# K and V evicted by one VectorE operation that adds their bias

## What was changed

VectorE evicts the whole bank, K and V, into `kv_row` with one addition of 512 columns, the bias being held in `bias_kv`. The bias is spread over the partitions once, by one matmul and one ScalarE copy in the first stage. The projection has six matmuls. ScalarE takes the squares from `kv_row` and copies no V. The next projection waits for the eviction only.

```diff
+                  ("wo", 0), ("q", 9), ("kvbias", 0), ("q", 10), ("scores", 0)] + ...      # act_order
+                ("wo", 0), ("kvbias", 0)] + [("q", t) for t in range(9, NT)] + ...         # pe_order
-        v = sb("v", [P, 2, D])
+        kv_row = sb("kv_row", [P, 2, 2 * D])
+        bias_kv = sb("bias_kv", [P, 2 * D])
...
-            def kv_copy(t):
-                act.wait_ge(kvp_ok, t + 1)
-                if t >= 2:
-                    act.wait_ge(kv_ok, t - 1)
-                act.activation(v[:, t % 2, :], ps[:, B_KV, D:2 * D], ACT.Copy)
+            def k_squares(t):
+                act.wait_ge(kvrow_ok, t + 1)
                 if t:
                     act.wait_ge(ss_ok, t)
-                act.activation(ksq[:, :], ps[:, B_KV, 0:D], ACT.Square, accum_out=ss[:, t:t + 1]).then_inc(ss_ok, 1)
+                act.activation(ksq[:, :], kv_row[:, t % 2, 0:D], ACT.Square, accum_out=ss[:, t:t + 1]).then_inc(ss_ok, 1)
...
+                elif c[0] == "kvbias":
+                    act.wait_ge(kvbias_ok, 1)
+                    act.activation(bias_kv[:, :], ps[:, B_KV, :], ACT.Copy).then_inc(bias_kv_ok, 1)
...
-            def project(o, cols, t):
-                mms = [(ones[:, :], bias_hl[:, cols])]
+            def project(o, cols, t, biased):
+                mms = [(ones[:, :], bias_hl[:, cols])] if biased else []
...
             def project_kv(t):
                 if t == 0:
                     pe.wait_ge(wlo_ok, 5)
-                    pe.wait_ge(marked_ok, NG)
+                    pe.wait_ge(bias_kv_ok, 1)
                 else:
-                    pe.wait_ge(kv_ok, t)
-                project(ps[:, B_KV, :], slice(D, 3 * D), t).then_inc(kvp_ok, 1)
+                    pe.wait_ge(kvrow_ok, t)
+                project(ps[:, B_KV, :], slice(D, 3 * D), t, False).then_inc(kvp_ok, 1)
...
+                elif c[0] == "kvbias":
+                    pe.wait_ge(marked_ok, NG)
+                    pe.matmul(ps[:, B_KV, :], ones[:, :], bias_hl[:, D:3 * D], start=True, stop=True).then_inc(kvbias_ok, 1)
...
             def keys_values(t):
                 c, s = tables(t)
-                kk, vv = ps[:, B_KV, 0:D], v[:, t % 2, :]
+                kk, vv = kv_row[:, t % 2, 0:D], kv_row[:, t % 2, D:2 * D]
                 pairs = kk[:, 0:ROT].rearrange("p (h two) -> p h two", two=2)
-                dve.wait_ge(ss_ok, t + 1)
+                dve.wait_ge(kvp_ok, t + 1)
+                if t == 0:
+                    dve.wait_ge(bias_kv_ok, 1)
+                else:
+                    dve.wait_ge(ss_ok, max(t - 1, 1))
+                dve.tensor_tensor(kv_row[:, t % 2, :], ps[:, B_KV, :], bias_kv[:, :], ALU.add).then_inc(kvrow_ok, 1)
+                dve.wait_ge(kvrow_ok, t + 1)
```

More of the change, by code:

```diff
@@ L132, in build @@
     act_order += [("q", 3), ("w", 3), ("q", 4), ("w", 4), ("q", 5), ("w", 1), ("q", 6), ("w", 2), ("q", 7), ("sd", 0), ("q", 8),
-                  ("wo", 0), ("q", 9), ("q", 10), ("scores", 0)] + [("q", t) for t in range(11, NT)] + [("kv", 0), ("silu", 0)]
+                  ("wo", 0), ("q", 9), ("kvbias", 0), ("q", 10), ("scores", 0)] + [("q", t) for t in range(11, NT)] + [("kv", 0), ("silu", 0)]
     pe_order = [("gate", 0), ("x", 0), ("logits", 0), ("x", 1), ("logits", 1), ("x", 2), ("logits", 2), ("x", 3), ("w", 0), ("key", 0),
@@ L136, in build @@
                 ("w", 3), ("q", 4), ("w", 4), ("q", 5), ("w", 1), ("q", 6), ("w", 2), ("q", 7), ("sd", 0), ("q", 8),
-                ("wo", 0)] + [("q", t) for t in range(9, NT)] + [("kv", 0), ("slots", 0), ("shared", 0)]
+                ("wo", 0), ("kvbias", 0)] + [("q", t) for t in range(9, NT)] + [("kv", 0), ("slots", 0), ("shared", 0)]
     pool_order = [("rstd", 0), ("rstd", 1), ("rstd", 2), ("rstd", 3), ("norm", 3), ("bias", 0), ("lo", 0, 0), ("lo", 0, 1), ("w", 0),
@@ L310, in build @@
         q_copied = sem("q_copied")
+        kvbias_ok = sem("kvbias_ok")
+        bias_kv_ok = sem("bias_kv_ok")
+        kvrow_ok = sem("kvrow_ok")
         kvp_ok = sem("kvp_ok")
@@ L684, in _ @@
                     q_copy(c[1])
+                elif c[0] == "kvbias":
+                    act.wait_ge(kvbias_ok, 1)
+                    act.activation(bias_kv[:, :], ps[:, B_KV, :], ACT.Copy).then_inc(bias_kv_ok, 1)
                 elif c[0] == "kv":
-                    kv_copy(c[1])
+                    k_squares(c[1])
             def gxT_copy(i):
@@ L729, in _ @@
                     if f[0] == "kv":
-                        kv_copy(f[1])
+                        k_squares(f[1])
                     elif f[0] == "hid":
@@ L781, in project_q @@
                 pe.wait_ge(lo_ok, 2 * (t // TG) + 2)
-                project(q_bank(t), slice(0, D), t).then_inc(q_ok, 1)
+                project(q_bank(t), slice(0, D), t, True).then_inc(q_ok, 1)
             def project_kv(t):
@@ L937, in shared_down @@
                     pe.wait_ge(shid_ok, 2 * NG)
-                    pe.wait_ge(kv_ok, NT)
+                    pe.wait_ge(kvrow_ok, NT)
                 if t >= 2:
```

## The program it belongs to

```python
QKV = jnp.einsum('bsd,ed->bse', X, W_in) + b_in
Q, K, V = jnp.split(QKV, 3, axis=-1)
Q = rope(Q, rot_dim)                              # rot_dim = 128
K = rope(K, rot_dim)
A = jnp.sum(feature_map(K) * V, axis=-2)          # feature_map: K over its norm
Y = A[:, None, :] * Q
Y = jnp.einsum('bsd,ed->bse', Y, W_out) + b_out
...
x = x + attention(layernorm(x)) + experts(layernorm(x))
```

## Baseline

| | us |
|---|---|
| median of three runs | 219.75 |
| the profiled execution | 219.48 |
| its span | 217.7 |
| TensorE (PE) busy | 184.8 (85%) |
| VectorE (DVE) busy | 150.6 (69%) |
| GpSimd (POOL) busy | 136.3 (63%) |
| ScalarE (ACT) busy | 97.0 (45%) |

### Its profile

One profiled execution on the slowest core, in us unless ns is written; L12 is line 12 of the kernel. 1 busy time (PEld: TensorE's weight loads), 2 busy tenths in 40 slices (PEclk: granted clock), 3 DMA queues, 4 the chain that ended last, 5 costly groups with the idle time before them and its releaser, 6 DMA issues. The chain is left out here.

```text
span 217.7 us, 4008 instructions
## 1 busy us (share of the span) xinstructions
PE 184.8 (85%) x1203; PEld 137.1 (63%) x1203; DVE 150.6 (69%) x452; ACT 97.0 (45%) x287; POOL 136.3 (63%) x125
## 2 busy tenths in 40 slices
PE   7999989369989989999899999998998399999000
PEld 7988879369755556555556565654564189999000
DVE  6867777999416467486657656958376875994994
ACT  2387588283534565355554435463537322222000
POOL 3369679864476778887768786788647740009900
PEclk9999999997999999999999999999999769999855
DMA  4999999996167899999998999899998459999255
GB/s 138 362 354 397 397 418 417 378 297 140 27 189 197 209 267 240 257 222 247 279 279 236 208 309 246 216 231 265 247 224 192 67 93 274 376 391 385 85 193 194
DMA packets 36733, 55.20 MB, mean 254 GB/s; under 512 B 5796, under 2 KB 28006, under 8 KB 36712
## 3 DMA queue, kind: packets, MB, share of 16 engines
q1 hardware_dynamic: 27328, 42.87, 59.1%
q0 software_dynamic: 6144, 9.44, 23.5%
q10 hardware_dynamic: 3240, 2.63, 3.7%
HBM read 37.36 MB, written 17.56 MB: 252 GB/s over the span
## 5 line engine op out<-in xcount | busy, mean ns | idle before, releaser
L586 POOL DMA_INDIRECT expert_sums<-eo,to_row x32 | 53.3, 1665 | 21.9 <-ACT eo L714 15.3
L954 PE MATMUL ps<-gu,gxT 128*64 128x192 f32 x256 | 27.9, 338 | 1.4 <-ACT gxT L692 1.1
L565 POOL DMA_INDIRECT gx<-token_rows,from_row x16 | 16.1, 1009 | 10.3 <-DVEq L1097 5.8
L769 PE MATMUL ps<-wT_hi,xT_lo 128*128 128x256 f32 (+1 forms) x64 | 22.2, 347 | 0.0
L769 PE MATMUL ps<-wT_hi,xT_hi 128*128 128x256 f32 (+1 forms) x64 | 22.1, 346 | 0.0
L769 PE MATMUL ps<-wT_lo,xT_hi 128*128 128x256 f32 (+1 forms) x64 | 22.1, 345 | 0.0
L987 PE MATMUL ps<-dn,hidT 96*64 96x256 f32 x128 | 21.3, 412 | 0.0
L954 PEld LDWEIGHTS ps<-gu,gxT 128*64 128x64 f32 x256 | 15.7, 136 | 7.9 <-issue 4.4
L714 ACT ACTIVATE eo<-ps 128x256 f32<-128x256 f32 x32 | 12.2, 382 | 18.0 <-PE ps L987 18.0
L769 PE MATMUL ps<-bias_hl,ones 128*128 128x256 f32 (+1 forms) x32 | 13.6, 424 | 6.9 <-ACT q L604 5.3
L610 ACT ACTIVATE v<-ps 128x256 f32<-128x256 f32 x16 | 6.1, 384 | 24.8 <-PE ps L769 24.8
(11 more groups left out here) (183 smaller groups left out, 518.4 us busy)
## 6 DMA issues: line engine op xcount, KB each, us to landing
gu<-_L_ffn_gate_up_proj_dram SPq DMA_DIRECT2D x64, 192.0 KB, 4.3
expert_sums<-zeros SPq DMA_DIRECT2D x10, 640.0 KB, 8.3
dn<-in_L_ffn_down_proj_dram SPq DMA_DIRECT2D x32, 192.0 KB, 4.3
x<-in_L_attn_X_dram SPq DMA_DIRECT2D x4, 512.0 KB, 6.0
token_rows<-q SPq DMA_DIRECT2D x4, 512.0 KB, 7.0
expert_sums<-q SPq DMA_DIRECT2D x4, 512.0 KB, 7.6
wT_hi<-expert_sums SPq DMA_DIRECT2D x8, 256.0 KB, 6.6
wT_lo<-expert_sums SPq DMA_DIRECT2D x8, 256.0 KB, 7.9
```

The source lines that it names most:

```text
L565: pool.indirect_dma_start(gx_row[i % GX], None, rows[:, :], bass.IndirectOffsetOnAxis(ap=from_row[:, i:i + 1], axis=0)).then_inc(gx_in[i % ...
L586: pool.indirect_dma_start(sums[:, :], bass.IndirectOffsetOnAxis(ap=to_row[:, i:i + 1], axis=0), eo[:, i % 4, :], None, compute_op=ALU.add) ...
L769: mm = pe.matmul(o, a, b, start=(m == 0), stop=(m == len(mms) - 1))
L954: mm = pe.matmul(ps[CAP * e:CAP * e + CAP, B_H, 0:2 * I], gxT[:, i % 2, kd, CAP * e:CAP * e + CAP], gu[:, i % NW, e, kd, :], start=(kd == ...
```

## Timing with the edit

The edit cost 0.66% of the run time.

The changed kernel takes 221.56 us (median of 20 runs, 219.75 to 224.03) against 220.61 us for the kernel before beside it (median of 20, 219.14 to 225.69). The ratio is 1.0066, with a 95% interval of 1.0038 to 1.0094: slower by 0.7%, about 1.4 us. A few executions of either kernel are in a slower state and the ratio leaves them out, so it gives more than the 0.95 us between the medians.

A forecast was written before the change was run, and what follows sets the result against it. The prediction took TensorE to set the pace in the expert loop: 219.75 - 3.75 (bias passes) - 1.5 (bank free sooner) + 1.25 (stalls passed on) = 215.75 us, with a range of 213.4 to 219.0 us.

The forecast's parts named there:

- The delay: ScalarE's later square and output copy in the expert loop, passed on through GpSimd's scatters with little slack: 1.25 us of stalls charged.
- The savings: On TensorE: 3.75 us for bias passes left out in the loop, and 1.5 us from the bank being free sooner.
- the bias pass costs 0.25 us a tile: Expert loop, TensorE: seven-pass K/V projection takes 1.80 to 1.90 us, six passes 1.60 us, so about 0.25 us per pass.
- 3.75 us come off the path: Expert loop: TensorE sets the pace, so fifteen tiles without the bias pass save 3.75 us.
- The bank is free sooner: Neighbouring projections: TensorE waits for one eviction, not all of keys_values; about 1.5 us of its 2.6 us wait returns.
- The size of the new operation: VectorE's eviction of 512 columns from PSUM takes 0.68 us, about 10 us in all.
- in time that it spent waiting: VectorE's added 10 us or so of evictions fall where it had waited, 16.7 us for the square before.
- its square ends some 0.3 us later: ScalarE loses a 0.38 us copy but waits 0.68 us for the eviction; square and expert-output copy end 0.3 us later.
- The way named as the strongest to the other side: ScalarE's copies and scatters set the pace; 0.3 us delay cancels 0.25 us saved: 220.5 us; slower by over 0.3%: 0.09.

## Afterwards

### Why the prediction was wrong

Forecast were 215.75 us and a gain of 4.0 us; measured was a loss of 0.66%, about 1.4 us (medians 221.56 against 220.61 us), outside the range of 213.4 to 219.0 us.

The main cause of the loss is an order. The eviction on VectorE stands between the projection and ScalarE's square of K, ScalarE works through its program in order, and the copy of the expert output behind the square became late by 15.2 us in sum (the time from the last matmul to the copy grew from 9.0 to 24.2 us over 32 passes). With the squares put behind that copy the changed kernel took 218.92 us, 0.9915 of the kernel before where it had been 1.0066: the order cost 3.3 us. With the 24 gathers behind the first eight left out, the same order changed nothing that shows (216.00 against 215.51 us), so the lateness costs its time only beside those gathers. That GpSimd passes it on, which scatters the copied output and with gathers needs at least 3.2 us a pass, fits this and is not shown by itself.

Forecast and measurement lie some 5.4 us apart, and two steps share it. The delay was charged 1.25 us and cost 3.3 us, 2.05 us more. The savings were credited 3.75 + 1.5 = 5.25 us, and with the squares behind the copy 1.9 us of gain was left, 3.35 us less. The delay turned the sign; the savings missed by more.

Point by point:

- That the bias pass costs 0.25 us a tile was right: in the chain of waits a projection took 1.59 to 1.60 us, where it had taken 1.80 to 1.90 us.
- That 3.75 us come off the path, since the chain of waits ran over TensorE, failed. With the bias pass put back the changed kernel took 1.0096 of the kernel before, with an interval of 1.0057 to 1.0135, against 1.0066 without the pass: beside the eviction the pass is worth 0.3%, not resolved from nothing, where 3.75 us would be 1.7%. In the kernel before, leaving the pass out gained 1.1% (2.4 us, interval 0.3 to 1.9%), and TensorE's matmuls waited 4.8 us instead of 2.7 us for `hid`, VectorE's product that they transpose. The chain of waits shows which engine came last, not how far behind the next one is. GpSimd's least time could have been added up ahead of the change: 24 times 3.2 us for a gather and a scatter, and three `rnorm` (inverse norms of K), about 80 us of a stretch of 85.5 us. That this is what swallowed the saving is argued; with the 24 gathers left out on both sides the change gained 3.5 us.
- The bank is free sooner, as forecast: TensorE's wait for it is gone. Whether it was worth the 1.5 us was not measured by itself.
- The size of the new operation was right, 692 ns against 0.68 us. The Trainium skill has a formula for this (VectorE: DVE Perf Modes, section on the TRN2 errata): an fp32 sum of two tensors takes (N + 151) / 0.96 ns, by estimate 691 ns for 512 columns; this trace agrees with 692 ns, here with one operand in PSUM.
- That it lies "in time that it spent waiting" was half wrong. VectorE was waiting before because the square came ahead of it in the chain; now the eviction comes ahead of the square, and of 15 evictions only 8 found VectorE waiting. For the other 7, projections lay in the bank while it was at earlier work.
- The step that turned the sign is "its square ends some 0.3 us later" and the 1.25 us charged for it. The 0.3 us took VectorE as ready at the end of the projection. Measured, the copy of the expert output came later by 15.2 / 15 = 1.0 us a tile on average (in one pass it waited 3.35 us, where it had waited 0.09 us), and taking that away gave back 1.5% (3.3 us).
- The way named as the strongest to the other side, ScalarE's copies and the scatters setting the pace, is the one nearest to what happened. It was priced at 220.5 us, a loss of 0.75 us where 1.4 us was measured, with the same 0.3 us of delay and nothing lost elsewhere; a slower kernel was held to be a chance of 9%.

The Trainium skill says of ScalarE's, VectorE's and GpSimd's queues that they are "strict FIFO" (PSUM — Partial Sum Buffer, section Engine vs sequencer instructions). The trace agrees: an output that was complete at 138.97 us was copied at 140.89 us, behind a square that waited 2.54 us.

Two rivals fit badly. A lower clock alone doesn't explain the loss: of the executions with a mean granted clock of 0.941 to 0.944, those of the changed kernel took 221.34 us (median of 7), those of the kernel before 219.77 us (median of 13) and 219.99 us (median of 7) in two sets of runs. At other clocks there are too few to compare. Nor does the order gain by itself: the kernel before with its copy of V and squares behind the output took 226.31 us, 1.0271 of before.

What stays open is how the late copies cost TensorE its time. TensorE's stall of 1.8 us at 150 us in the changed kernel's trace is as long with the squares put behind the copy, and in the kernel before without the bias pass; of the traces with all gathers the changed kernel's alone has a second one, at 122 us, and one trace does not say how often it comes. Open is also how much of the relief without gathers was GpSimd's time and how much the data that were not moved, and what the missing pass is worth beside the eviction (0.3%, within the uncertainty).

### What to carry to other kernels

An operation moved to another engine also moves a wait: ask what stands behind the instruction that now waits, in the program order of its engine, and whether the engine waited for is itself up to date. Before crediting a saving on the busiest engine, add up the least time per pass of the next one; a chain of waits that runs over one engine says nothing of the distance. Here a reordering of three lines turned a loss of 0.7% into a gain of 0.85%.

### What the runs showed of the hardware

GpSimd's scatters with addition landed 3.8 to 7.2 us after issue in the changed kernel (median 5.5 us, of the 16 of 32 whose landing the trace has). Two chains of them alternate, and when GpSimd ran at 3.2 us a pass a scatter waited up to 1.9 us for the one two passes earlier, three times in the loop (4.7 us; 1.1 us, once, before). The instruction's own 1.6 us don't show this.

TensorE's stall at 150 us in the profiled execution of the changed kernel, 1.8 us of waiting, had a cost of its own there. The busy times by window (from:to, length, busy time of PE, PEld, DVE, ACT and POOL, granted clock, DMA share, GB/s):

```profile
150.00:152.00 2.00, 1.04 (x9) 0.61 (x10) 1.89 (x6) 0.34 (x2) 1.70 (x2) 1.00 1.03 289
152.00:155.00 3.00, 3.00 (x10) 1.97 (x10) 2.75 (x11) 1.00 (x6) 2.38 (x3) 0.51 0.76 164
```

After TensorE had been busy for 1.04 of 2 us, the granted clock stood at 0.51 for the next 3 us, in effect the lower level of 1.2 GHz, and the six passes of the shared layer at 152.07 us took 2.81 us where they take 1.58 us at full clock: 1.2 us of this execution. With the bias pass put back, a stall of 1.6 us at the same place was followed by full clock (1.00 over the next 3.6 us).
